# An adjacency-gather layer: a list's empty places get an index past the gather's bound

## What was changed

`EMPTY` stays a row of zeros in DRAM, but empty places no longer point to it. One more matmul at the head of each list puts `NO_NODE` in every place; the one-hot matmuls now make two sums side by side, of the node's number and of the hits in the place (1 or 0), from a table with both (`in_turn[:, n, 0]` and `[:, n, 1]`). VectorE multiplies the hits by `EMPTY - NO_NODE` and adds the two sums, so that a filled place gets its node and an empty one 8192. The gathers have a bound of `N` = 4096, past which nothing is moved and no error raised. `late_in` is set to zero early in the kernel, half by VectorE, half by GpSimd.

```diff
+NO_NODE = 8192
...
-    index_ps = [psum[0:LANES, b, 0:TURNS * FILLED] for b in (3, 1)]
+    index_ps = [psum[0:LANES, b, 0:2 * TURNS * FILLED] for b in (3, 1)]
...
         def indices(n):
             pe.wait_ge(lanes_ready, n + 1)
+            pe.wait_ge(late_cleared, 3)
+            pe.matmul(index_ps[n], ones_half[0:1, 0:LANES], no_node[:, :], start=True, stop=False)
             for t in range(SCAN):
-                mm = pe.matmul(index_ps[n], in_lane[:, n, :, t], node_in_turn[:, n, :, t], start=(t == 0),
-                               stop=(t == SCAN - 1))
+                mm = pe.matmul(index_ps[n], in_lane[:, n, :, t],
+                               in_turn[:, n, :, :, t].rearrange("p two k -> p (two k)"), start=False, stop=(t == SCAN - 1))
...
+        def clear_late():
+            dve.memset(late_in[:, 0:SLOTS // 2, :], 0.0).then_inc(late_cleared, 1)
...
         def nodes_of(n, turned_at):
             dve.wait_ge(dve_step, turned_at)
-            dve.tensor_tensor(node_in_turn[:, n], in_turn[:, n], across(node, 0, TURNS * FILLED),
+            dve.tensor_tensor(in_turn[:, n, 0], in_turn[:, n, 1], across(node, 0, TURNS * FILLED),
                               ALU.mult).then_inc(lanes_ready, 1)
...
         def index_of(n):
             dve.wait_ge(index_made, n + 1)
-            by_turn = index_ps[n].rearrange("p (k h) -> p k h", h=TURNS)
+            taken = index_ps[n].rearrange("p (two k h) -> p two k h", two=2, h=TURNS)
+            step(dve.tensor_scalar(filled[:, :, :], taken[:, 1], float(EMPTY - NO_NODE), None, ALU.mult))
             for h in range(TURNS):
-                ins = dve.tensor_scalar(index[h * LANES:(h + 1) * LANES, n * FILLED:(n + 1) * FILLED], by_turn[:, :, h],
-                                        float(EMPTY), None, ALU.add)
+                ins = dve.tensor_tensor(index[h * LANES:(h + 1) * LANES, n * FILLED:(n + 1) * FILLED], taken[:, 0, :, h],
+                                        filled[:, :, h], ALU.add)
             ins.then_inc(index_ready, 1)
...
         invert_scalars()
+        clear_late()
         statistics(0)
...
         def gather(k):
             pool.wait_ge(index_ready, k // FILLED + 1)
+            pool.wait_ge(late_cleared, 3)
             pool.indirect_dma_start(late_in[:, k, :], None, nodes[k // FILLED][:, :],
-                                    bass.IndirectOffsetOnAxis(ap=index[:, k:k + 1], axis=0)).then_inc(gathered[k], 16)
+                                    bass.IndirectOffsetOnAxis(ap=index[:, k:k + 1], axis=0),
+                                    bounds_check=N, oob_is_err=False).then_inc(gathered[k], 16)
...
         pool.tensor_scalar(var_eps, var_scale, EPS, None, ALU.mult).then_inc(coef_set, 1)
+        pool.memset(no_node[:, 0:TURNS * FILLED], float(NO_NODE))
+        pool.memset(no_node[:, TURNS * FILLED:], 0.0).then_inc(late_cleared, 1)
+        pool.memset(late_in[:, SLOTS // 2:, :], 0.0).then_inc(late_cleared, 1)
```

More of the change, by code:

```diff
@@ L205, in fast_program @@
     place_turn = sb("place_turn", [P, PARTS * SCAN], I16)
-    in_turn = sb("in_turn", [P, PARTS, TURNS * FILLED, SCAN], F16)
-    node_in_turn = sb("node_in_turn", [P, PARTS, TURNS * FILLED, SCAN], F16)
+    in_turn = sb("in_turn", [P, PARTS, 2, TURNS * FILLED, SCAN], F16)
+    no_node, filled = sb("no_node", [1, 2 * TURNS * FILLED], F16), sb("filled", [LANES, FILLED, TURNS])
     in_lane = sb("in_lane", [P, PARTS, LANES, SCAN], F16)
@@ L215, in fast_program @@
     gathered = [sem(f"gathered{k}") for k in range(SLOTS)]
+    late_cleared = sem("late_cleared")
     eps_set, const_ready, tables_ready, zq_cleared = sem("eps_set"), sem("const_ready"), sem("tables_ready"), sem("zq_cleared")
@@ L709, in turns_of @@
             dve.wait_ge(dve_step, placed)
-            return mark(dve.tensor_tensor(in_turn[:, n], across(place_turn, n, TURNS * FILLED), turn_n[:, :, :],
+            return mark(dve.tensor_tensor(in_turn[:, n, 1], across(place_turn, n, TURNS * FILLED), turn_n[:, :, :],
                                           ALU.is_equal))
```

## The program it belongs to

```python
h = jnp.maximum(_layernorm(x), 0.0)                        # x: 4096 x 512
x = x + gnn(h, adj, ...)                                   # adj: 4096 x 4096
#   support = act_quant(relu(act_quant(h) @ weight_quant(weight)))
#   output  = adj @ support
h = jnp.maximum(_layernorm(x), 0.0)
x = x + attention_gnn(h, ...)
# adj: bernoulli(0.000488281) or the diagonal, times uniform(0.05, 1)
```

## The kernel as it stood

| | before |
|---|---|
| median of 3 runs | 72.34 us (71.97 to 73.15) |
| the profiled execution, its own time | 71.97 us |
| its span on the slowest core (4) | 70.2 us (the cores: 66.0 to 70.2) |
| TensorE matmuls busy | 45.4 us, 65% |
| VectorE busy | 44.8 us, 64% |
| ScalarE busy | 38.6 us, 55% |
| GpSimd busy | 27.5 us, 39% |
| moved by DMA | 11.10 MB, of it 3.15 MB by the gathers' queue |
| gathers issued | 27.0 to 42.5 us |
| granted TensorE clock, mean of core 4 | 0.891 |

### Its profile

The page is one execution under the profiler, slowest core; times in us unless marked ns, Lnnn a source line. Parts: engine busy times, 40 slices in busy tenths (PEclk is TensorE's granted clock), DMA queues, the critical chain, the costliest instruction groups (busy, mean ns, idle before and its releaser), DMA issues. The chain is left out here.

```text
span 70.2 us, 1052 instructions; the slowest of 8 cores (66.0 to 70.2 us)
## 1 busy us (share of the span) xinstructions
PE 45.4 (65%) x289; PEld 26.2 (37%) x289; DVE 44.8 (64%) x126; ACT 38.6 (55%) x88; POOL 27.5 (39%) x51
## 2 busy tenths in 40 slices
PE   0300082997906399999899999999999999000000
PEld 0200050855804397355674444534554443000000
DVE  2600016667968949307969994999999997994000
ACT  1601589037799960199822538996999577110000
POOL 5987400017195806681007995406260006700000
PEclk9999999999999855569999999999999999955555
DMA  0679999999999950399701775720000000334400
GB/s 0 119 152 292 348 278 259 284 338 308 324 282 292 389 215 19 67 256 284 292 4 14 221 182 154 251 84 0 0 0 0 0 0 0 149 149 159 158 6 0
DMA packets 2522, 11.10 MB, mean 158 GB/s; under 512 B 338, under 2 KB 338, under 8 KB 2130
## 3 DMA queue, kind: packets, MB, share of 16 engines
q1 hardware_dynamic: 1872, 7.87, 35.9%
q0 software_dynamic: 640, 3.15, 15.5%
q10 hardware_dynamic: 2, 0.00, 0.0%
HBM read 9.96 MB, written 1.05 MB: 157 GB/s over the span
## 5 line engine op out<-in xcount | busy, mean ns | idle before, releaser
L307 PE MATMUL psum<-ones,ident 128*128 128x256 f16 x61 | 10.8, 335 | 6.3 <-DMA w_sb<-weight 6.3
L328 PE MATMUL psum<-wq,xqT 128*128 128x512 f16 x48 | 13.2, 420 | 0.0
L915 POOL DMA_INDIRECT late_in<-nodes,index x8 | 8.1, 1009 | 9.2 <-DVE index L727 7.5
L504 ACT ACTIVATE sr<-psum,sc 128x512 uint16<-128x512 f32 x12 | 8.1, 685 | 5.5 <-PE psum L328 5.5
L347 PE MATMUL psum<-support,lo 128*128 128x512 f16 x32 | 10.4, 380 | 0.1
L347 PE MATMUL psum<-support,hi 128*128 128x512 f16 x32 | 10.2, 379 | 0.0
L307 PEld LDWEIGHTS psum<-ones,ident 128*128 128x128 f16 x61 | 6.8, 121 | 8.5 <-DMA w_sb<-weight 6.3
L629 DVE BATCH_NORM_STATS2 x_bn<-x_in 128x6 f32<-128x512 f32 x4 | 2.6, 681 | 8.5 <-DMA x_in<-own_x 8.5
L905 POOL TENSOR_SCALAR zq<-x_in,x_lin 128x512 uint8<-128x512 f32 x4 | 3.7, 941 | 9.7 <-DVE x_lin L640 9.6
L496 ACT ACTIVATE xqT<-psum,byte_top 128x1024 f16<-128x1024 f16 x6 | 6.6, 1108 | 1.2 <-PE psum L317 1.1
L328 PEld LDWEIGHTS psum<-wq,xqT 128*128 128x128 f16 x48 | 4.9, 106 | 6.0 <-issue 1.7
(11 more groups left out here) (98 smaller groups left out, 75.8 us busy)
## 6 DMA issues: line engine op xcount, KB each, us to landing
scan<-adj_scan SPq DMA_DIRECT2D x2, 1024.0 KB, 15.1
scan<-adj_scan SPq DMA_DIRECT2D x2, 768.0 KB, 16.7
w_sb<-weight SPq DMA_DIRECT2D x2, 512.0 KB, 6.8
x_in<-own_x SPq DMA_DIRECT2D x2, 512.0 KB, 9.6
adj_in<-own_adj SPq DMA_DIRECT2D x1, 1024.0 KB, 20.9
out<-res SPq DMA_DIRECT2D x4, 256.0 KB, 2.4
late_in<-nodes,index POOLq DMA_INDIRECT x8, 4.9
par_row<-scalars ACTq DMA_DIRECT2D x1, 0.0 KB
```

What stands on the lines that cost most here:

```text
L307: pe.matmul(keep_ps, ident[:, :], ones[:, :].bitcast(F16), start=True, stop=True)
L328: mm = pe.matmul(psum[:, I_BANK + i % 2, :], xqT[:, p % 2, i % 2 * FT + c, :], wq[:, c, :], start=(c == 0), stop=(c == FT - 1))
L504: act.activation(sr[:, p % 2, i % 2, :], psum[:, I_BANK + i % 2, :], ACT.Relu, scale=sup_coef).then_inc(sr_ready, 1)
L915: pool.indirect_dma_start(late_in[:, k, :], None, nodes[k // FILLED][:, :], bass.IndirectOffsetOnAxis(ap=index[:, k:k + 1], axis=0)).then_ ...
```

## Timing with the edit

Change in run time: +1.5%.

The changed kernel takes 72.82 us (median of 12 runs, 72.34 to 74.16), the kernel before 71.97 us beside it (12 runs, 70.97 to 73.15). The ratio is 1.0154 with a 95% interval of 1.0112 to 1.0197: slower by 1.1 us, clear of the noise and inside 2%. The medians are of all runs; the ratio compares fast runs with fast runs. The profiled execution took 72.62 us, its slowest cores, 0 and 3, span 70.8 us.

A forecast was written before the change was run, and what follows sets the result against it. The prediction took VectorE and TensorE together as the bound, with no wait for gathered rows. Memsets and fewer rows counted nothing; the second list's extra work gave 72.34 + 0.3 = 72.6 us, range 71.5 to 73.9.

The forecast's parts named there:

- within 2%: Whole kernel: time within 2% of the kernel before, chance 0.83; faster by over 2% 0.06, slower by over 2% 0.11.
- the sum of what the list's way gets longer by: Each list takes 0.3 us longer from one more matmul, one more VectorE operation and second operands; only the second's counts.
- The two memsets cost nothing.: Clearing late_in: VectorE's 2.7 us fits in 7.25 us of idleness, GpSimd's 4.6 us at worst in 7.61 us.
- Fewer rows moved bring nothing.: Gathers: 0.56 of 11.1 MB stay away; the last lands at 47.4 us, is read at 48.06, so earlier landing gains nothing.
- One matmul more per list, 0.07 us.: On the path at each list: one added matmul, sized at 0.07 us from 3.9 us over 56.
- absorbed: First list: its 0.3 us disappears in VectorE's later wait for TensorE, while the second list's goes to the end.
- One VectorE operation more, 0.2 us, and 0.05 us for the second operands.: Each list: one more VectorE operation with its wait, about 0.2 us; four writes reading a second operand, perhaps 0.05 us.
- TensorE's clock: A shift of the clock, 0.5 of full speed in some slices, may move the time either way; no size given.
- The strongest way to be slower: Bounds check adds some 0.5 us per gather on GpSimd; the last lands 2.0 us later, 0.6 free: 74.1 us.

## Review

### Why the prediction was right in its verdict and short in its sum

The time of 72.82 us lies in the range of 71.5 to 73.9, and the change is within 2%, as forecast. The step that failed is the sum of what the list's way gets longer by: 0.3 us was forecast, 1.1 us was measured (ratio 1.0154, interval 1.0112 to 1.0197). It counted the new operations of the second list alone. That the time still fell in the range is owed to the range's width.

Three stretches of the traces serve below. The kernel makes two lists; the second is made from TensorE's counts of the hits, by which VectorE numbers them, to the list's matmuls ("counts to list"), then to the list written by VectorE, and then to the coefficients by which the second pair of gathered tiles is normalised ("coefficients").

- **The two memsets cost nothing.** Right. They take 2.62 us on VectorE and 2.65 us on GpSimd, in stretches where both engines wait for x.
- **Fewer rows moved bring nothing.** Right. 0.64 MB of 3.15 stay away on core 3, 0.56 on core 0, and no wait for a gather stands on the way to the end in either trace. A gather's landing takes 4.0 to 4.8 us by core (medians), 4.4 to 5.5 before.
- **One matmul more per list, 0.07 us.** It takes 0.12 us from its start to that of the next, and the first list's is not absorbed: TensorE's order of work carries it on. From the hits found to the first list's matmuls it is 3.37 us instead of 3.25 on most cores.
- **One VectorE operation more, 0.2 us, and 0.05 us for the second operands.** Nearly right. The first is 0.19 to 0.20 us, the second nothing. From the list's matmuls to the list written it is 2.85 us instead of 2.64 on all cores. As forecast, only the second list's counts.
- **So the lists' own operations cost 0.12 + 0.12 + 0.21 = 0.45 us by the stretches, where 0.3 us was forecast.** The first list's matmul was taken as absorbed, and a matmul sized at 0.07 us instead of 0.12; VectorE's part, 0.25 us with the second operands, was slightly too large.
- **What the sum left out, first: a pause in VectorE's instruction stream, 0.29 us.** VectorE loses time at a point that moves with the instructions ahead of it. In the kernel before it was 0.17 us inside the numbering of the second list; in the changed kernel, with two operations and a wait more ahead, 0.46 us at the head of the same numbering. That work is the way to the second list, so the stretch from counts to list grew by 0.41 us (2.36 to 2.77), 0.12 of it the new matmul and 0.29 the pause. With four matmuls of no use put into TensorE's wait, which keep the clock up (next point) and leave the pause in, the kernel measured 1.0093 (1.0029 to 1.0158), 0.67 us; the stretches give 0.12 + 0.41 + 0.21 = 0.74 us. With six memsets of one column put far ahead on VectorE the pause left the numbering altogether, and the changed kernel measured 1.0038 (0.9965 to 1.0111), 0.28 us; the stretches give 0.45 - 0.17 = 0.28 us, as the kernel before keeps its pause. Both intervals are wider than the pause's share, so that is read from the stretches; with the new arithmetic alone, and no clearing and no bound, the ratio was 1.0097 (1.0036 to 1.0158).
- **Second: TensorE's clock.** The prediction named it and said that it may move the time either way, and gave it no term. Because VectorE was later, TensorE waited longer ahead of the second list's small matmuls, 0.35 us on core 0 (before, 0.06 to 0.30), and right behind them the granted clock fell from full to half (2.4 to 1.2 GHz) on 6 of 8 cores; it does so on none in the kernel before. The stretch from the list written to the coefficients rose from 6.60 to 7.74 us on those six. It shows in the timed runs as well: the mean granted clock of all cores, in the runs that the ratios use, is 0.901 with the change, 0.915 without, 0.917 with the filling matmuls and 0.920 with the pause moved. With VectorE held up by 0.71 us ahead of the second list of the kernel before, and nothing of the change in it, the clock fell there on 5 of 8 cores too. The Trainium skill, "TensorE: Matmul & The Clock Gate", section "What's actually happening", says that half speed is the default and that activity releases it. By that rule, the trace agrees: with four matmuls of no use in the wait, the clock stayed full behind the list on all eight cores, though only two of these had the shorter first stretch at half clock (next point).
- **The fall's 1.14 us do not reach the end whole.** The two cores without it had a longer first stretch at half clock, around the first list, 6.8 us instead of 3.4: from the first list's matmuls to the coefficients the six take 19.7 to 20.3 us and the two 19.8 and 20.0. In the kernel before it is 18.0 to 18.5 us with the shorter stretch and 18.9 to 19.2 with the longer. The fall makes the early cores as late as the late ones, and the metric is the slowest core. What is left for it is 1.11 - 0.74, an estimate of about 0.4 us. The times do not show that share: the ratios with and without the fall (1.0154 and 1.0093) have overlapping intervals, and the runs behind them average 72.75 and 72.85 us, each beside a kernel before of its own time (71.7 and 72.2 us).
- **The strongest way to be slower, that the gathers' bound lengthens GpSimd's work to 74.1 us.** It lengthens it: by 0.05 us a gather and by 0.5 to 0.66 us ahead of each list's first. But the kernel before with the bound alone measured 0.9950 (0.9896 to 1.0003). GpSimd's normalising of the first gathered tile ends 0.65 us after one of VectorE's operations whether it starts early or late, so the delay disappears there.

The main cause, then: the changed kernel is slower not through what it moves or clears but because its second list is ready later. Of 1.1 us the lists' own operations are 0.45 us, VectorE's shifted pause is 0.29 us, and about 0.4 us, by subtraction, is left for the fall of TensorE's clock that came with the longer wait. The last two are side effects, and both are gone when only the pause is moved away: with six small memsets put far ahead on VectorE no core's clock falls behind the list, and the ratio is 1.0038 (0.9965 to 1.0111).

What the pause is, and what decides its place, stays open: three memsets more on the kernel before did not bring it to where the changed kernel has it but took it out of the numbering (ratio 0.9995, 0.9924 to 1.0066). It is open as well why two cores of the changed kernel, where TensorE waited 0.52 and 0.70 us, kept their clock behind the list, while one that waited 0.56 us lost it; what sets the two apart is their longer first stretch at half clock.

### What to carry to other kernels

On an engine's serial way to a list or an address, a change adds more than its operations' time: compare the starts of the unchanged operations around it as well, since instructions added far ahead can move a pause into that way, and a few idle instructions in a stretch of waiting can move it out, to a place that has to be measured. Where TensorE waits beside a run of small matmuls, a few tenths of a microsecond more can cost a later stretch at half clock: read the granted clock of every core and not of the slowest alone, and try matmuls of no use in the wait. Here they kept the clock up, while what that gained in time stayed inside the noise. Bytes saved in a gather that nothing waits for are worth nothing.

### What the runs showed of the hardware that was not expected

- The clock fell with TensorE hardly idle: on 6 of 8 cores of the changed kernel, behind 0.35 to 0.56 us of waiting and 2.1 us of matmuls of 32 columns. With 0.77 to 0.94 us of waiting, in the kernel before with VectorE held up, it fell on 5 of 8. In the six other kernels it fell on none; there the wait was filled or at most 0.38 us. On cores with a first stretch at half clock of 6.8 us instead of 3.4 it fell on one of 34.
- VectorE's pause of 0.17 to 0.46 us sits in no instruction's duration. It shows only in starts: 0.24 us from one start to the next, for two operations that otherwise follow after 0.08.
- A bound on an indirect DMA costs GpSimd 0.05 us a gather and a delay of 0.5 us (second list) to 0.66 us (first) ahead of the first, although no row is skipped.
- Rows past the bound still leave packets: the queue has 640 with and without them, with more of them small (441 under 512 B instead of 338 over all queues, on core 3). A gather's landing there took 4.8 us (median) for a fifth less data, and 4.4 us in the kernel before; the cores of one kernel differ by more.
